# Low-rank products added by VectorE, and the first keys and queries of a cross-attention computed inside the state-space mix

### Which function is being tuned?

```python
# layer 0, state space: decays, then y = scan; the kernel does it as a masked 128x128 product per head
out = ((y + D_param * x4) * silu(z4)).reshape(B_, L, 256) @ W_out
x = x + out
# layer 0, cross-attention on the normalised x
q = layernorm(x) @ w_q                 # 128 x 1024
k, v = split(context @ w_kv)           # 96 x 1024 each
out = softmax(q k^T * SCALE) v @ w_out + b_out
# layer 1, cross-attention: low-rank terms on all four weights (rank 32)
def _lora(t, down, up, alpha): return t @ down @ up * (alpha[0] / 32)
q_in = x @ Wq + _lora(x, q_down, q_up, q_alpha)          # likewise k, v on the text tokens
ipa_k = ipa_ctx @ Wk_ipa ; ipa_v = ipa_ctx @ Wv_ipa      # 4 image tokens
out = attention(q_in, k_in, v_in) + attention(q_in, ipa_k, ipa_v)
return out @ Wo + bo + _lora(out, o_down, o_up, o_alpha)
```

### What was edited?

- The low-rank factors get buffers of their own that live through the whole state space, and their loads are issued in the projection stage, behind those of layer 1's weights. Two of the buffers are set to zero by GpSimd in the setup. The factors down are packed side by side in three strips of 128 columns, so that three transposes do for all; the up factor of the output weight is laid out as a block diagonal of 128x512.
- A half of a weight is now one product of the low-rank factors in PSUM, and VectorE scales it by alpha, adds the weight and writes it back. The identity product and ScalarE's copy are gone.
- The mix also computes, for batches 0 and 1 of layer 0's cross-attention, the keys, the norm, the transposed x and the queries. Cross-attention starts with the scores of batch 0.
- The steps stand in two places of a turn: behind the sum of decays, and ahead of the wait for the transposed y. 21 uses share the two banks.
- The transposes of B and C read them where they are, so GpSimd's copies are gone; GpSimd multiplies the decays by the triangle from batch 1 on, which ScalarE did before.
- The image weights are loaded into the buffer that later holds the probabilities.

```diff
+        self.low = {"down": early("c1_down", [P, 3, P]), "up": early("c1_up", [3 * RANK, INNER]), "up_o": early("c1_up_o", [P, NCH, D]),
+                    "alpha": early("c1_alpha", [P, NCH])}
...
+    load_low_rank_weights(pg, sp)
...
+            nc.gpsimd.memset(pg.low["down"][:, 0, :], 0.0).then_inc(bias_zeroed, 1)
+            nc.gpsimd.memset(pg.low["up_o"][:, :, :], 0.0).then_inc(bias_zeroed, 1)
...
+class CrossStart:
+
+    DONE = 2
+
+    def __init__(self, pg, ctx, side):
+        sb = lambda n, s: pg.sbuf(f"ca0_{n}", s, ctx=ctx, side=side)
+        two = lambda n, s: [sb(f"{n}{p}", s) for p in range(2)]
+        self.norm = sb("st", [P, NB, 6]), sb("mv", [P, NB, 2]), sb("ve", [P, NB]), sb("rs", [P, NB])
+        self.xn, self.xt = two("xn", [P, D]), two("xt", [P, P])
+        self.qt, self.kt = two("qt", [P, NT, P]), two("kt", [P, NT, P])
...
         self.img2, self.wq_t = self.w["img2"], self.w["wq_t"]
 
-        uses = ["down_qkv", "down_o0", "down_o1", "image"] + [c + h for c in "qkvo" for h in "01"] + ["wq_t0", "wq_t1"]
+        uses = ["down", "q0", "q1", "k0", "k1", "v0", "v1", "o0", "o1", "image", "K00", "wq_t0", "K01", "x", "wq_t1", "K10",
+                "K11", "Q00", "Q01", "Q10", "Q11"]
         self.count = {u: i + 1 for i, u in enumerate(uses)}
+        self.counter = {u: self.added if u[0] in "qkvo" else self.read for u in uses}
+        self.nth = {u: sum(self.counter[v] is self.counter[u] for v in uses[:i + 1]) for i, u in enumerate(uses)}
+        self.before = {u: uses[i - 2] for i, u in enumerate(uses) if i >= 2}
...
+    def wait_free(self, eng, u):
+        eng.wait_ge(self.counter[u], self.nth[u])
+
     def free_bank(self, pe, u):
-        if self.count[u] > 2:
-            pe.wait_ge(self.read, self.count[u] - 2)
+        if u in self.before:
+            self.wait_free(pe, self.before[u])
...
     def tensor_down(self, pe):
-        pg, w, nc = self.pg, self.w, self.pg.nc
-        pg.wait_loads(pe, "low_rank")
-        pg.wait_loads(pe, "cross1")
-        for m, c in enumerate("qkv"):
-            rows = P if c == "q" else DC
-            mm = nc.tensor.transpose(self.bank("down_qkv")[0:RANK, m * P:m * P + rows], w["down"][c][:, :], pg.ident[0:rows, 0:rows])
+        self.pg.wait_loads(pe, "low_rank")
+        for m in range(3):
+            mm = self.pg.nc.tensor.transpose(self.bank("down")[:, m * P:(m + 1) * P], self.pg.low["down"][:, m, :], self.pg.ident[:, :])
         mm.then_inc(self.ready, 1)
...
+    def tensor_product(self, pe, c, h):
+        low, nc, u = self.pg.low, self.pg.nc, f"{c}{h}"
+        self.free_bank(pe, u)
+        self.wait_free(pe, "down")
+        ps = self.bank(u)
+        if c != "o":
+            rows, ranks = P if c == "q" else DC, slice(RANK * "qkv".index(c), RANK * "qkv".index(c) + RANK)
+            mm = nc.tensor.matmul(ps[0:rows, :], self.down_t[ranks, 0, 0:rows], low["up"][ranks, 512 * h:512 * (h + 1)],
+                                  start=True, stop=True)
+        else:
+
+            mm = nc.tensor.matmul(ps[:, :], self.down_t[:, 1 + h, :], low["up_o"][:, :, :].rearrange("p i d -> p (i d)"),
+                                  start=True, stop=True)
         mm.then_inc(self.ready, 1)
...
     def tensor_wq_t(self, pe, h):
         u = f"wq_t{h}"
...
+        self.wait_free(pe, f"q{h}")
...
+    def tensor_keys(self, pe, n, h):
+        pg, u = self.pg, f"K{n}{h}"
+        self.free_bank(pe, u)
+        pg.wait_loads(pe, "cross0")
+        for t in range(4):
+            mm = pg.nc.tensor.matmul(self.bank(u)[:, t * P:(t + 1) * P], pg.cross_w[0]["k"][:, (4 * h + t) * P:(4 * h + t + 1) * P],
+                                     pg.ctx_t[:, n, :], start=True, stop=True)
+        mm.then_inc(self.ready, 1)
+
+    def tensor_x(self, pe):
+        self.free_bank(pe, "x")
+        pe.wait_ge(self.xn_ready, 2)
+        for n in range(2):
+            mm = self.pg.nc.tensor.transpose(self.bank("x")[:, n * P:(n + 1) * P], self.start.xn[n][:, :], self.pg.ident[:, :])
+        mm.then_inc(self.ready, 1)
+
+    def tensor_queries(self, pe, n, h):
+        u = f"Q{n}{h}"
+        self.free_bank(pe, u)
+        self.wait_free(pe, "x")
+        for t in range(4):
+            mm = self.pg.nc.tensor.matmul(self.bank(u)[:, t * P:(t + 1) * P], self.pg.cross_w[0]["q"][:, (4 * h + t) * P:(4 * h + t + 1) * P],
+                                          self.start.xt[n][:, :], start=True, stop=True)
+        mm.then_inc(self.ready, 1)
+
+    def tensor_first(self, pe, j):
+
+        if j == 0:
+            self.tensor_down(pe)
+        elif j == 1:
+            self.tensor_product(pe, "q", 1)
+            self.tensor_product(pe, "k", 0)
+        elif j == 2:
+            self.tensor_product(pe, "v", 0)
+            self.tensor_product(pe, "v", 1)
+        elif j == 3:
+            self.tensor_product(pe, "o", 1)
+        elif j == 4:
+            self.tensor_keys(pe, 0, 0)
+            self.tensor_wq_t(pe, 0)
+        elif j == 5:
+            self.tensor_x(pe)
+            self.tensor_wq_t(pe, 1)
+        elif j == 6:
+            self.tensor_keys(pe, 1, 1)
+        elif j == 7:
+            self.tensor_queries(pe, 0, 1)
+            self.tensor_queries(pe, 1, 0)
+
+    def tensor_second(self, pe, j):
+
+        if j == 0:
+            self.tensor_product(pe, "q", 0)
+        elif j == 1:
+            self.tensor_product(pe, "k", 1)
+        elif j == 2:
+            self.tensor_product(pe, "o", 0)
+        elif j == 3:
+            self.tensor_image(pe)
+        elif j == 4:
+            self.tensor_keys(pe, 0, 1)
+        elif j == 5:
+            self.tensor_keys(pe, 1, 0)
+        elif j == 6:
+            self.tensor_queries(pe, 0, 0)
+        elif j == 7:
+            self.tensor_queries(pe, 1, 1)
 
...
     def scalar_down(self, act):
-        act.wait_ge(self.ready, self.count["down_qkv"])
-        for m, c in enumerate("qkv"):
-            rows = P if c == "q" else DC
-            ins = self.pg.nc.scalar.activation(self.down_t[c][:, 0:rows], self.bank("down_qkv")[0:RANK, m * P:m * P + rows],
-                                               ACT.Identity, scale=self.alpha[0:RANK, m:m + 1])
-        ins.then_inc(self.read, 1)
-
-    def scalar_down_o(self, act, h):
-        act.wait_ge(self.ready, self.count[f"down_o{h}"])
-        self.pg.nc.scalar.activation(self.down_t["o"][:, 512 * h:512 * (h + 1)], self.bank(f"down_o{h}")[0:RANK, :], ACT.Identity,
-                                     scale=self.alpha[0:RANK, 3:4]).then_inc(self.read, 1)
+        act.wait_ge(self.ready, self.count["down"])
+        self.pg.nc.scalar.copy(self.down_t[:, :, :].rearrange("p m n -> p (m n)"), self.bank("down")[:, 0:3 * P]).then_inc(self.read, 1)
 
...
-    def scalar_product(self, act, c, h):
-        u = f"{c}{h}"
-        act.wait_ge(self.ready, self.count[u])
-        rows = P if c in "qo" else DC
-        self.pg.nc.scalar.copy(self.half(c, h), self.bank(u)[0:rows, :]).then_inc(self.read, 1)
...
+    def vector_product(self, dve, c, h):
+        u = f"{c}{h}"
+        if u == "q0":
+            self.pg.wait_loads(dve, "cross1")
+            dve.wait_ge(self.alpha_scaled, 1)
+        dve.wait_ge(self.ready, self.count[u])
+        rows, m = P if c in "qo" else DC, "qkvo".index(c)
+        self.pg.nc.vector.scalar_tensor_tensor(self.half(c, h), self.bank(u)[0:rows, :], self.alpha[0:rows, m:m + 1], self.half(c, h),
+                                               ALU.mult, ALU.add).then_inc(self.added, 1)
...
+    def vector_first(self, dve, j, x_done):
+        if j == 1:
+            self.vector_product(dve, "q", 1)
+            self.vector_product(dve, "k", 0)
+        elif j == 2:
+            self.vector_product(dve, "v", 0)
+            self.vector_product(dve, "v", 1)
+        elif j == 3:
+            self.vector_product(dve, "o", 1)
+            self.vector_stats(dve, x_done)
+        elif j == 4:
+            self.vector_apply(dve)
+
+    def vector_second(self, dve, j):
+        if j == 0:
+            self.vector_product(dve, "q", 0)
+        elif j == 1:
+            self.vector_product(dve, "k", 1)
+        elif j == 2:
+            self.vector_product(dve, "o", 0)
...
+    def gpsimd_constants(self, pool):
+        self.pg.wait_loads(pool, "low_rank")
+        self.pg.nc.gpsimd.tensor_scalar(self.alpha[:, :], self.pg.low["alpha"][:, :], 1 / RANK, None, ALU.mult).then_inc(self.alpha_scaled, 1)
         for t in self.img2:
...
+    def gpsimd_rstd(self, pool):
+        _, _, ve, rs = self.start.norm
+        pool.wait_ge(self.var_ready, 1)
+        self.pg.nc.gpsimd.tensor_tensor(rs[:, 0:2], ve[:, 0:2], self.pg.neg_half[:, 0:2], ALU.pow).then_inc(self.rstd_ready, 1)
 
...
-            load_low_rank_weights(pg, sp)
+            load_image_weights(pg, sp, steps.ipa)
             load_cross0_weights(pg, sp)
...
         def _(pool):
-            for n in range(NB):
-                if n == 2:
-                    fold.gpsimd_zeros(pool)
```

(159 more changed lines are left out.)

153 lines of the change are left out of this document (52 added, 101 removed).

### What did one profiled run look like?

One profiled execution on the slowest core, in us unless ns is written; L12 is line 12 of the kernel. 1 busy time (PEld: TensorE's weight loads), 2 busy tenths in 40 slices (PEclk: granted clock), 3 DMA queues, 4 the chain that ended last, 5 costly groups with the idle time before them and its releaser, 6 DMA issues. The chain is left out here.

```text
span 730.7 us, 13342 instructions
## 1 busy us (share of the span) xinstructions
PE 661.4 (91%) x5216; PEld 545.8 (75%) x5216; DVE 383.0 (52%) x1053; ACT 294.4 (40%) x615; POOL 183.1 (25%) x276
## 2 busy tenths in 40 slices
PE   3887899889999899987999977899999899999997
PEld 2575745778888778877666656788887698888886
DVE  3585233256665765653566643466666654444443
ACT  3686342333434332322444434445554443333331
POOL 6102100126566830001010020145545511111110
PEclk9989679699999999998899988899999999999999
DMA  7303200100000011000000020000000011111101
GB/s 193 96 1 75 55 1 0 44 2 1 2 1 23 23 43 31 15 1 1 1 2 2 2 79 9 1 2 1 1 2 1 1 44 44 44 44 44 45 0 30
DMA packets 23470, 18.46 MB, mean 25 GB/s; under 512 B 5576, under 2 KB 20208, under 8 KB 23408
## 3 DMA queue, kind: packets, MB, share of 16 engines
q1 hardware_dynamic: 23408, 17.60, 8.6%
HBM read 16.68 MB, written 0.52 MB: 24 GB/s over the span
## 5 line engine op out<-in xcount | busy, mean ns | idle before, releaser
L2379 ACT ACTIVATE sb_ca_kt<-bank 128x512 f32<-128x512 f32 x75 | 44.9, 599 | 119.0 <-PE bank L2290 118.7
L2303 PEld LDWEIGHTS bank<-sb_ff_down,sb_ca_o 128*128 128x128 f32 x768 | 88.1, 192 | 1.2
L2303 PE MATMUL bank<-sb_ff_down,sb_ca_o 128*128 128x128 f32 x768 | 88.5, 275 | 0.0
L2290 PE MATMUL bank<-sb_ff_xt_high,sb_ff_low 128*128 128x512 f32 x192 | 78.4, 408 | 5.1 <-DVE sb_ca_o L2458 2.6
L2458 DVE TENSOR_TENSOR sb_ca_o<-sb_ca_kt,bank 128x512 f32<-128x512 f32 x75 | 51.3, 687 | 55.2 <-ACT sb_ca_kt L2379 54.5
L2290 PE MATMUL bank<-sb_ff_xt_high,sb_ff_high 128*128 128x512 f32 x192 | 75.6, 394 | 0.0
L2290 PE MATMUL bank<-sb_ff_xt_low,sb_ff_high 128*128 128x512 f32 x192 | 75.4, 392 | 0.0
L1396 ACT ACTIVATE sb_shared<-bank 128x512 f32<-128x512 f32 (+1 forms) x64 | 36.0, 594 | 71.4 <-PE bank L1244 71.3
L2465 DVE SCALAR_TENSOR_TENSOR sb_x<-bank,sb_ff_cw,sb_x 128x128 f32<-128x128 f32 x128 | 35.9, 344 | 43.4 <-PE bank L2303 43.4
L1483 DVE TENSOR_REDUCE sb_ca_m<-bank 128x4 f32<-128x512 f32 (+1 forms) x64 | 40.5, 675 | 31.2 <-PE bank L1219 31.1
L1525 DVE TENSOR_TENSOR sb_ca_o<-bank,sb_ca_rinv 128x384 f32<-128x384 f32 (+1 forms) x90 | 46.2, 513 | 3.1
(11 more groups left out here) (387 smaller groups left out, 1304.7 us busy)
## 6 DMA issues: line engine op xcount, KB each, us to landing
sb_ff_w<-in_L_ffn_w_dram SPq DMA_DIRECT2D x8, 256.0 KB, 2.8
sb_ff_gate_up<-in_L_ffn_w_gate_dram SPq DMA_DIRECT2D x8, 256.0 KB, 2.7
sb_ff_gate_up<-in_L_ffn_w_up_dram SPq DMA_DIRECT2D x8, 256.0 KB, 3.0
sb_ff_down<-in_L_ffn_w_down_dram SPq DMA_DIRECT2D x8, 256.0 KB, 3.7
sb_ff_w<-in_L_ffn_w_dram SPq DMA_DIRECT2D x8, 128.0 KB, 2.8
sb_x<-in_x_dram SPq DMA_DIRECT2D x1, 512.0 KB, 4.8
sb_c_o<-in_L_xattn_w_out_dram SPq DMA_DIRECT2D x1, 512.0 KB, 8.1
sb_c_q<-in_L_xattn_Wq_dram SPq DMA_DIRECT2D x1, 512.0 KB, 3.8
```

What stands on the lines that cost most here:

```text
L2290: mm = nc.tensor.matmul(ps[k % BK][:, :], wp[p][:, g, t * P:(t + 1) * P], xs[xp][:, cols], start=(q == 0), stop=(q == 2))
L2303: mm = nc.tensor.matmul(y_ps[n][:, b * D:(b + 1) * D], h[n][:, t, b * P:(b + 1) * P], down[p][:, t, :], start=(t == 0), stop=(t == FT - 1))
L2379: nc.scalar.activation(s[i % BK][:, :], gate_ps[i % BK][:, :], ACT.Silu).then_inc(act_done, 1)
```

### What were the times without the change?

| | before |
|---|---|
| time, median of 2 runs | 734.6 us |
| profiled execution, its own time | 732.45 us |
| its span in the trace | 730.7 us |
| TensorE busy (products) | 661.4 us, 91% of the span |
| VectorE busy | 383.0 us, 52% |
| ScalarE busy | 294.4 us, 40% |
| GpSimd busy | 183.1 us, 25% |
| mean granted TensorE clock | 0.948 of full speed |

### What was predicted before the run?

TensorE was taken to set the pace: 62 us at the full clock and about 8 lost to the clock make 70 against 80.2; plus 1.2 us of shorter start, less 0.6, about 11 us gained: 723 us, between 716 and 729.

### Did it help?

Faster: a run takes 3.0% less time than it did.

| | before | after |
|---|---|---|
| time, median | 732.9 us (10 runs, 722.3 to 745.4) | 707.5 us (11 runs, 702.1 to 714.9) |
| span of the profiled execution | 730.7 us | 705.9 us |
| mean granted TensorE clock in it | 0.948 | 0.961 |
| from the first y product of the mix to the first transposed maximum | 80.2 us | 52.4 us |

The ratio is 0.9704, with a 95% interval of 0.9653 to 0.9755: 3.0% faster, some 22 us. The ratios leave out executions more than 1.5% above the fastest of their kernel, so they are not the quotients of the medians. The prediction said 723 us, between 716 and 729.

A forecast was written before the change was run, and what follows sets the result against it.

The forecast's parts named there:

- The dropped identity product: In the mix, one of two products per half of a weight goes: eight times 1.06, so 8.5 us less.
- VectorE hides: In the mix's turns, VectorE's additions, some 0.7 us each, should hide: about 5 us of work against TensorE's 7 per turn.
- A ping-pong between TensorE and VectorE: Two shared banks in the mix: 19 uses each wait 0.7 us, giving back 20 us, 740 us; slower by over 2%: 0.01.
- The sum of the turns at the full clock: Mix turns 54.5 us; with 1 of waits, 1.5 of barrier, 4.7 from first scores to the maximum: 62 us.
- The moved keys and queries: Projections moved into the mix's turns cost 8.2 us there, 0.3 for transposes; some cover waits of 0.2 to 0.7 us.
- The clock: In the stretch, half clock still invited by image products and transposes, but less than before: about 8 us lost.
- two more memsets: In the setup, two more memsets lengthen it by 0.6 us.
- A shorter way to the first y product: Start shorter by 1.2 us: four triangles fewer on ScalarE, no copies ahead of the transposes.
- the wait for the factors' DMA: In the mix, TensorE's wait of 1.4 us disappears, since the factors are loaded a stage earlier.

### Why was the prediction wrong?

The forecast was 723 us (716 to 729), some 11 us faster; the kernel took 707.5 us against 732.9, a ratio of 0.9704. The direction was right; the forecast gain was less than half of the 25.4 us between the medians, and half of what the ratio gives (22 us).

Two terms are used below. The stretch runs from the first y product of the mix to the first transposed maximum of layer 0's cross-attention: 80.2 us in the profile before, 52.4 after. A time at the full clock is a length times the granted clock in it, an estimate that treats waits as if they shrank with the clock too.

**The main cause, as measured.** Two parts of the change carry the gain, about equally, and they add. With the identity products put back alone the kernel took 717.2 us; with the start of cross-attention put back alone, 717.7; with both, 727.5, which the ratio of 0.9978 (0.9932 to 1.0025) can't tell from the kernel before. The first part is work that TensorE no longer does: span times granted clock rose from 678.3 to 686.8 us when the products came back, at the same clock. The second part is mostly the granted clock: with the start put back, span times clock rose by 1.6 us only, while the mean clock fell from 0.961 to 0.950, 8 us; put back on top of the identity products, it cost 10.3 us, with 0.960 falling to 0.951. In the profile before, the start took 16.9 us at a clock of 0.74; in the changed kernel 6.6 us are left of it. What makes the clock fall there was not separated. Over the whole change, span times clock fell by 12.5 us (690.8 to 678.3) and the median clock rose from 0.944 to 0.961, 12 to 13 us more.

**The dropped identity product: right.** It was priced at eight times 1.06 = 8.5 us. Put back, it cost 8.0 us in the stretch at the full clock, 8.5 in the program, and 9.6 by the medians.

**VectorE hides: right.** VectorE was to have about 5 us of work a turn against TensorE's 7; it had 3.3 against 5.7 (26.1 and 45.4 us busy in the eight turns). The additions took 0.74 us each where a row shows one, and among TensorE's waits in the stretch none longer than 0.3 us is for one of them. A ping-pong between TensorE and VectorE over the two shared banks, which the prediction named as the way to a slower kernel, did not come. Its price was also summed wrongly: 20 us given back on 723 are 743, not 740.

**The sum of the turns at the full clock: the step that failed.** The eight turns of the mix were put at 54.5 us at the full clock, the whole stretch at 62. They measure 42.6, waits included, and 47.7. The 62 is what the kernel before needed (61.3), so by this sum the change took no work away at all; its forecast gain was all in the clock. More than half of the excess is what one gets by taking a row's duration for what the row costs. A row of y products lasts 1.00 us, but the next product starts 0.84 us behind it; 0.38 us of transposes cost 0.22, 1.02 us of summed decays 0.86. A bare turn is 3.1 us (a turn of the changed kernel took 4.74 us, less 1.0 for keys and 0.66 for transposes), where the durations of its rows add up to 3.9. In a variant that computes the keys and queries in both stages, the same turns ran at a clock of 1.00 throughout: the durations of TensorE's rows in them sum to 49.7 us, and they took 42.5. The other 5 us of the 54.5 stay open, since the prediction doesn't say what it is made up from. Starts of successive rows, which the timeline of the kernel before shows too, give the sum without this error.

**The factors in strips.** The change packs the low-rank factors in strips of 32 partitions. That this lets two products run side by side was missed. The products for the second half of q's weight and the first of k's read different groups of 32 partitions and write different banks; both together took 1.05 us in the changed kernel, as long as one alone. The Trainium skill says so in "TensorE: Matmul & The Clock Gate", Part 3 (Packing small matmuls): products whose operands lie in distinct row groups of the array run concurrently. The trace agrees. It is 1 us here, since the other products share a strip (the two halves for v took 1.9 us) or stand apart.

**The moved keys and queries: right in the work, wrong in what it is worth.** They were priced at 8.2 us in the turns, eight halves, and measure 0.9 to 1.1 us a half, near the price. In the balance, which the run with the start put back alone shows, they add 4.4 us to the mix, as part of them fills waits of up to 1 us there, and take 7.3 from the start, at the full clock. The start of cross-attention, once the mix ends, took 6.6 us at a clock of 0.77 for the 6.2 forecast.

**The clock: too little given back.** 8 us were expected to be lost in the stretch; 4.7 were, in the profile, against 18.9 before. The half clock around the image products, from 91 to 98 us, cost 3 us, as feared; in the kernel before it lasted from 79 to 99. The one over the end of the mix and the start of cross-attention shrank from 14 us to 7, of which 3 lie in the stretch. "TensorE: Matmul & The Clock Gate" in the Trainium skill describes this in Part 1: the throttled state is the default, activity releases it, and gaps bring it back. The trace agrees for the start of cross-attention, where the clock fell at 118.6 us behind waits of 1.9 us for GpSimd and 1.6 for VectorE; it shows more than that at the image products, where the clock fell to 0.50 while TensorE was busy 100% of the window with products of 32 columns.

**The small terms.** The setup grew by the 0.6 us forecast for two more memsets (the norm begins at 9.38 us instead of 8.78); no run separates them. A shorter way to the first y product, 1.2 us, can't be seen: it stands at 69.2 us instead of 67.8, and between 67.5 and 70.3 in the variants. Whether the wait for the factors' DMA, 1.4 us, was worth its length can't be told: with that wait taken out of the kernel before, the ratio was 0.9986 (0.9926 to 1.0046), and 1.4 us are well inside that interval.

### What carries over to other kernels?

Sum a full engine's time from the starts of successive rows, not from their durations: pipelined rows overlap, and here the sum of durations was 49.7 us for 42.5, a sixth too high, which hides more than half of the work that the change removed. A sum for the new kernel is also worth setting beside the same time of the old one: 62 against 61.3 us at the full clock would have shown that it credited the change with no work. Where the time of one kernel scatters with the granted clock, compare span times clock beside the time; it separated a gain in work (8.5 us) from one in clock (8 us) with four executions of each variant. The start of cross-attention, a stage of many hand-overs between engines, paid twice here, with its waits and with the half clock (16.9 us at 0.74); moving its products into the busy stage ahead of it was worth some 10 us.

### What did the runs show that was not expected?

- Span times mean granted clock stayed within 2.5 us over executions of the changed kernel that were 12.8 us apart in time, and within 8.6 us over those of the kernel before, 18.2 us apart.
- More work did not make the program slower: with keys and queries computed in both stages it took 712.6 us (711.2 to 715.9), in cross-attention alone 717.7 (712.9 to 718.8), with 6.9 us more work at the full clock and the median clock at 0.967 and 0.950.
- The clock can fall while TensorE is fully busy. Windows of the changed kernel around the image products (weights of 96x128, loaded for 32 columns each), length, busy times, PEclk:

```profile
82.00:88.00 6.00, 6.00 (x28) 3.46 (x27) 4.83 (x10) 1.24 (x3) 2.89 (x5) 1.00 0.00 0
88.00:94.00 6.00, 6.00 (x39) 5.42 (x38) 2.43 (x10) 0.87 (x2) 2.97 (x5) 0.78 0.02 4
94.00:98.00 4.00, 4.00 (x16) 3.45 (x17) 1.61 (x4) 1.83 (x5) 0.00 (x0) 0.50 0.00 0
98.00:104.00 6.00, 6.00 (x44) 4.86 (x44) 2.97 (x10) 2.80 (x6) 0.00 (x0) 0.99 0.00 0
```

  TensorE is busy throughout, with products of 512 columns up to 88 us and of 32 columns from 89 to 94. In the profile of the kernel that computes the keys twice the same products ran at 1.00, so they don't force the fall, and no run shows that they bring it on.
- Without TensorE's wait for the factors' DMA at 75 us, one profile of the kernel before looked 9 us better in the stretch, yet the ratio of the times was 0.9986 (0.9926 to 1.0046). A single profile of a stage whose clock wanders is not a measurement of it.
